# A decoder layer on one core: inverse times scores in column halves, sums of squares in one block, a new order of steps

## The edit

The sums of squares of the eight q and k heads go into one block of 128 columns instead of two: each of four column groups accumulates two products with a constant that puts head e's sum in row e of the group. One transpose in place of two then follows. The product of inverse and scores is made for 64 rows alone, those that are read later, with two heads side by side in the array's column halves; ScalarE copies the result in two instructions in place of one. The lists of steps of all five engines are replaced.

```diff
--- before.py
+++ after.py
@@ -54,7 +54,7 @@
 _at = 0
 for _name, _width in (("ident", P), ("upto", P), ("later", P), ("below", P),
                       ("level", BLK), ("sub_eye", SUB * HALF),
-                      ("iota", NCOL), ("parity", 2), ("row0", 1)):
+                      ("iota", NCOL), ("parity", 2), ("row0", 1), ("pick", 2 * BLK)):
     CONST[_name] = (_at, _at + _width)
     _at += _width
 CONST_COLS = _at
@@ -83,6 +83,7 @@
     put("sub_eye", ((p[:, :, None] // 64 * HALF + j == i) * 1.0).reshape(P, SUB * HALF))
     put("iota", np.tile(np.arange(NCOL)[None, :], (P, 1)))
     put("row0", (p % 32 == 0) * 1.0)
+    put("pick", np.tile((np.arange(2)[:, None] == np.arange(BLK)[None, :]) * 1.0, 1).reshape(1, -1) * np.ones((P, 1)))
     put("parity", (p % 32 // HD == np.arange(2)[None, :]) * 1.0)
     return c

@@ -111,22 +112,25 @@


 ORDER = dict(
-    pe="b_w1@2 b_cT@2 a_qkv3@1 a_qk@1 b_x2T@2 b_v@2 b_router@2 a_vT0@1 b_gu0@2 b_gu1@2 b_gu2@2 a_xT b_gu3@2 a_ba "
-       "b_dn0@2 b_dn1@2 a_qkv0 a_qkv1 b_k@2 a_dec1 a_dec0 b_y1T@2 a_vT1@1 b_q@2 c_s a_kk a_la0@1 a_ss a_la1@1 "
-       "c_pT0 c_pT1 a_st a_lb0@1 a_lb1@1 c_pT2 a_pa@1 c_pT3 a_pb@1 c_R c_pv a_mt@1 c_xo w_cen@1 a_sz0@1 a_sz1@1 "
-       "a_o0@1 c_y2T a_o1@1 c_h a_z0 c_lg c_c0 c_c1 c_wT a_z1 c_spread a_qkv2 b_oT0 c_pj0 b_oT1 c_pj1 b_w0".split(),
-    act="c_c0@3 c_te@3 c_wT@3 c_c1@3 a_z1@1 b_oT0@2 a_qkv2@1 b_oT1@2 b_sum@2 a_mix2@1 b_cT@2 a_qkv3@1 b_x2T@2 "
-       "b_rl@2 a_z0@1 a_sum w_gate@0 b_rt@2 b_sg0@2 a_xT a_mix3@1 b_sg1@2 a_ba a_ln a_seg a_qkv0 a_qkv1 a_dec1 "
-       "b_y1T@2 a_dec0 a_mix0 a_mix1 b_q@2 a_sq c_exp0 a_st w_cen@1 c_exp1 c_exp2 c_exp3 c_pT0 c_pT1 a_zf@1 "
-       "a_zo@1 c_R a_mt@1 a_sz0@1 a_sz1@1 c_y2T a_o0@1 c_h a_o1@1 c_lt".split(),
-    dve="c_gc0@3 c_gc1@3 c_weight@3 a_conv20@1 a_conv21@1 a_conv22@1 c_sum3@3 b_hid@2 c_y3@3 b_x2@2 b_v@2 b_top@2 "
-       "a_u0@1 a_conv30@1 a_conv31@1 a_score@1 a_xn w_gate@0 a_conv32@1 b_act0@2 b_act1@2 b_ys0@2 b_ys1@2 "
-       "a_conv00 a_conv01 b_y1@2 a_conv02 a_conv10 a_conv11 a_conv12 b_k@2 a_zin@1 c_max0 c_max1 a_lower c_max2 "
-       "a_u1@1 a_la0@1 c_max3 a_la1@1 a_ss a_lb0@1 a_lb1@1 w_spread@1 c_pT0 a_pa@1 c_rec c_pT1 a_lt w_cen@1 c_ao "
-       "a_low@1 c_sum2 c_y2 c_lb w_cenT@1 w_out@1 a_core0@1 c_route c_y4@3 a_core1@1".split(),
-    pool="a_osc1@2 c_y2b@3 a_sub0@1 a_sub1@1 c_ln2@3 b_rs@2 c_ln3@3 b_xh@2 a_xr@1 a_sub2@1 a_x w_res@0 b_rd@2 "
-       "b_rt@2 a_ga a_rq@1 a_g b_ln0@2 a_sc w_cen@1 w_pack@1 b_y1b@2 b_mask c_ln1 c_rx a_osc0@1 c_sig".split(),
-    sp="a_in@1 c_out@4 a_w1@1 a_w2@1 b_in a_l1 a_l2".split(),
+    pe="w_cen@2 a_lb1@2 a_vT1@2 c_pT1@3 a_pa@2 c_pT2@3 a_st@1 c_pT3@3 a_pb@2 c_R@3 c_pv@3 a_mt@2 c_xo@3 a_sz0@2 "
+       "a_sz1@2 a_o0@2 c_y2T@3 a_o1@2 c_h@3 a_z0@1 c_lg@3 a_z1@1 c_c0@3 c_wT@3 c_c1@3 c_spread@3 a_qkv2@1 "
+       "c_pj0@3 b_oT0@2 c_pj1@3 b_oT1@2 b_w0@2 b_w1@2 b_cT@2 a_qkv3@1 a_qk@1 b_x2T@2 b_v@2 b_router@2 b_gu0@2 "
+       "a_vT0@1 b_gu1@2 a_xT b_gu2@2 a_ba b_gu3@2 b_dn0@2 b_dn1@2 a_qkv0 a_qkv1 a_dec1 b_y1T@2 a_dec0 b_k@2 "
+       "b_q@2 c_s a_kk a_la0@1 a_ss a_la1@1 a_lb0@1 c_pT0".split(),
+    act="c_c1@3 c_te@3 a_qkv2@1 b_oT0@2 b_oT1@2 w_cen@1 a_mix2@1 b_sum@2 b_cT@2 a_qkv3@1 b_x2T@2 a_z1@1 b_rl@2 "
+       "a_sum b_sg0@2 b_rt@2 a_xT b_sg1@2 a_ba a_z0@1 w_gate@0 a_mix3@1 a_ln a_seg a_qkv0 a_qkv1 b_y1T@2 a_dec1 "
+       "a_dec0 b_q@2 a_mix0 a_mix1 a_sq c_exp0 a_st c_exp1 c_exp2 c_exp3 c_pT0 c_pT1 a_zf@1 a_zo@1 c_R a_mt@1 "
+       "a_sz0@1 a_sz1@1 c_y2T a_o0@1 c_h a_o1@1 c_lt c_c0 c_wT".split(),
+    dve="c_max1@3 a_zin@2 a_lower@1 a_la0@2 c_y4@4 a_la1@2 c_max2@3 c_max3@3 a_lb0@2 a_lb1@2 a_pa@2 c_pT0@3 "
+       "a_u1@2 c_rec@3 a_ss@1 w_spread@2 c_pT1@3 c_ao@3 a_low@2 c_sum2@3 c_y2@3 a_lt@1 c_lb@3 w_cenT@2 c_route@3 "
+       "a_core0@2 a_core1@2 c_gc0@3 c_gc1@3 a_conv20@1 w_out@2 w_cen@1 a_conv21@1 c_weight@3 c_sum3@3 a_conv22@1 "
+       "b_hid@2 c_y3@3 b_x2@2 b_v@2 a_score@1 b_top@2 a_xn a_u0@1 a_conv30@1 b_act0@2 a_conv31@1 a_conv32@1 "
+       "b_act1@2 b_ys0@2 b_ys1@2 w_gate@0 a_conv00 b_y1@2 a_conv01 a_conv02 a_conv10 b_k@2 a_conv11 a_conv12 "
+       "c_max0".split(),
+    pool="b_rd@4 a_sub1@3 b_rt@4 a_ga@2 a_sub2@3 a_g@2 b_ln0@4 b_y1b@4 b_mask@4 a_rq@3 a_sc@2 c_ln1@4 c_rx@4 "
+       "c_y2b@4 w_res@1 w_cen@2 w_pack@0 a_osc0@3 c_sig@4 a_osc1@3 a_sub0@2 c_ln2@4 b_xh@3 b_rs@3 a_xr@2 c_ln3@4 "
+       "a_x@1".split(),
+    sp="b_in@2 c_out@4 a_l1@1 a_l2@1 a_in@1 a_w1@1 a_w2@1".split(),
 )


@@ -217,7 +221,7 @@
         decay = sb("decay", [P, HV, P])
         kkT2 = [sb(f"kkT{i}", [P, HV, P]) for i in range(2)]
         scoreT = sb("scoreT", [P, HV, P])
-        sqk, ssT = acc[:, 0:QK_BLOCKS, :], acc[:, 0:2, :]
+        sqk, ssT = acc[:, 0:QK_BLOCKS, :], acc[:, 0, :]
         diag = sb("diag", [P, HV, BLK])
         zblk = sb("zblk", [P, HV, BLK])
         xblk = sb("xblk", [P, HV, BLK])
@@ -537,15 +541,15 @@
             def a_ss(n):
                 pe.wait_ge(*ba_ok(n))
                 pe.wait_ge(*sq_ok(n))
-                for q in range(4):
-                    last = mm(A[1][32 * q:32 * q + 32, 0:2 * P], ones[:, :], sqk[:, 2 * q:2 * q + 2, :], start=True, stop=True)
+                for e in range(2):
+                    for q in range(4):
+                        last = mm(A[1][32 * q:32 * q + 32, 0:P], con("pick")[:, BLK * e:BLK * e + BLK],
+                                  sqk[:, 2 * q + e, :], start=(e == 0), stop=(e == 1))
                 last.then_inc(ss_ps.sem, 1)

             def a_st(n):
                 pe.wait_ge(*ssT_ok(n))
-                for e in range(2):
-                    last = tr(A[1][:, (2 + e) * P:(3 + e) * P], ssT[:, e, :], ident)
-                last.then_inc(st_ps.sem, 1)
+                tr(A[1][:, 2 * P:3 * P], ssT, ident).then_inc(st_ps.sem, 1)

             def values(n, half):
                 pe.wait_ge(*mixed_ok(n, 3 + half))
@@ -633,8 +637,9 @@
                 pe.wait_ge(*lower_ok(n))
                 pe.wait_ge(*u_ok(n, 1 + half)).then_inc(passed.sem, 1)
                 for b in range(4):
-                    h = 4 * half + b
-                    last = mm(A[1 + half][:, b * P:(b + 1) * P], zfull[:, h, :], scoreT[:, h, :], start=True, stop=True)
+                    h, part = 4 * half + b, (TOP, BOT)[b % 2]
+                    last = mm(A[1 + half][part, b // 2 * P:(b // 2 + 1) * P], zfull[:, h, TOP], scoreT[:, h, :],
+                              start=True, stop=True)
                 last.then_inc(sz_ps.sem, 1)

             def read(n, half):
@@ -905,7 +910,7 @@

             def a_st(n):
                 act.wait_ge(*ss_ps(n))
-                fn(ssT, A[1][:, 0:2 * P].rearrange("p (e t) -> p e t", t=P), ACT.Copy).then_inc(ssT_ok.sem, 1)
+                fn(ssT, A[1][:, 0:P], ACT.Copy).then_inc(ssT_ok.sem, 1)

             def a_ln(n):

@@ -939,7 +944,9 @@

             def score_z(n, half):
                 act.wait_ge(*sz_ps(n, 1 + half))
-                fn(scoreT[TOP, 4 * half:4 * half + 4, :], quad(A[1 + half])[TOP, :, :], ACT.Copy).then_inc(sz_ok.sem, 1)
+                for b, part in enumerate((TOP, BOT)):
+                    last = fn(scoreT[TOP, 4 * half + b:4 * half + 4:2, :], quad(A[1 + half])[part, 0:2, :], ACT.Copy)
+                last.then_inc(sz_ok.sem, 1)

             def read(n, half):
                 act.wait_ge(*o_ps(n, 1 + half))
@@ -1091,7 +1098,7 @@
             def a_ss(n):
                 dve.wait_ge(*st_ps(n))
                 ts(sse[:, :].rearrange("p (q e) -> p q e", e=2),
-                   A[1][:, 2 * P:4 * P].rearrange("p (e q r) -> p q e r", q=4, r=32)[:, :, :, 0], EPS_RMS, None, ALU.add).then_inc(sse_ok.sem, 1)
+                   A[1][:, 2 * P:3 * P].rearrange("p (q r) -> p q r", r=BLK)[:, :, 0:2], EPS_RMS, None, ALU.add).then_inc(sse_ok.sem, 1)

             def values(n, half):
                 if not first(n):
```

## The program it belongs to

```python
q, k, v = split(silu(causal_dwconv(x @ W_qkv)))          # 4 heads q, 4 heads k, 8 heads v, 128 wide
q = q * rsqrt(sum(q * q) + EPS) ; k = k * rsqrt(sum(k * k) + EPS)
def step(S, inp):                                         # the gated delta rule, 512 steps
    S = S * exp(gt)[..., None, None]
    kv = einsum('bhk,bhkv->bhv', kt, S)
    S = S + einsum('bhk,bhv->bhkv', kt, (vt - kv) * bt[..., None])
    return S, einsum('bhk,bhkv->bhv', qt, S)
...
x = layernorm(x + attn(x))        # delta rule, output product, top-2 of 8 experts
x = layernorm(x + xattn(x, ctx))  # 16 heads, softmax over 128 keys
x = layernorm(x + ffn(x))         # 16 columns, the best one weighted
```

## The kernel as it stood

| | |
|---|---|
| Time, median of 3 runs | 2217.8 us (2208.71 to 2221.39) |
| The profiled execution's own span | 2214.6 us |
| TensorE matmuls (PE) busy | 2018.0 us, 91% |
| VectorE (DVE) busy | 1523.5 us, 69% |
| ScalarE (ACT) busy | 1449.3 us, 65% |
| GpSimd (POOL) busy | 1042.2 us, 47% |
| Chain that ended last, by engine | PE 60%, DVE 25%, ACT 7%, issue 4% |
| Mean granted TensorE clock | 0.944 |

### Profiler output for the unedited kernel

One profiled execution on the slowest core, in us unless ns is written; L12 is line 12 of the kernel. 1 busy time (PEld: TensorE's weight loads), 2 busy tenths in 40 slices (PEclk: granted clock), 3 DMA queues, 4 the chain that ended last, 5 costly groups with the idle time before them and its releaser, 6 DMA issues.

```text
span 2214.6 us, 57042 instructions
## 1 busy us (share of the span) xinstructions
PE 2018.0 (91%) x20842; PEld 1712.5 (77%) x20842; DVE 1523.5 (69%) x4652; ACT 1449.3 (65%) x4290; POOL 1042.2 (47%) x2741
## 2 busy tenths in 40 slices
PE   4599999999999999999999999999999999999986
PEld 3477887777887778888778788777888877888774
DVE  3377667777677777776777766777777677777643
ACT  3477666776666776766776666677666677666542
POOL 1544554444454444555444445444445544445421
PEclk7799999999999999999999999999999999999986
DMA  7000010010010011011011011001001101101000
GB/s 235 12 15 12 16 17 11 12 18 15 15 18 14 10 18 17 13 17 18 7 17 17 13 17 17 12 12 18 15 14 17 17 7 17 17 12 17 15 4 5
DMA packets 228214, 43.91 MB, mean 20 GB/s; under 512 B 211776, under 2 KB 225104, under 8 KB 227168
## 3 DMA queue, kind: packets, MB, share of 16 engines
q1 hardware_dynamic: 227936, 40.27, 9.5%
HBM read 29.62 MB, written 10.62 MB: 18 GB/s over the span
## 4 chain that ended last, share of the span: by engine, by line
PE 60%; DVE 25%; ACT 7%; issue 4%; SPq 2%; POOL 2%; DMA 0%; DVEq 0%; POOLq 0%; ACTq 0%
DVE acc L1088 11%; PE bank_b L699 10%; PE bank_b L803 5%; PE bank_a L525 5%; DVE y1p L1217 4%; PE bank_b L707 3%; PE bank_a L512 3%; PE bank_a L637 3%; ACT prob L995 3%; PE bank_a L644 3%; PE bank_a L569 2%; PE bank_b L826 2%; PE bank_b L660 2%; PE bank_b L748 2%; PE bank_b L773 2%
## 5 line engine op out<-in xcount | busy, mean ns | idle before, releaser
L1088 DVE SCALAR_TENSOR_TENSOR acc<-ypad,convw,acc 128x128 f32<-128x128 f32 x1536 | 446.7, 364 | 75.1 <-ACT acc L882 75.1
L1398 POOL TENSOR_TENSOR rqk<-sse,nhalf 128x8 f32<-128x8 f32 x32 | 53.2, 1663 | 469.3 <-DVE sse L1093 469.3
L512 PE MATMUL bank_a<-xnT,wqkvz 128*128 128x128 f32 x2048 | 250.0, 279 | 2.4 <-DVE u L1164 2.4
L512 PEld LDWEIGHTS bank_a<-xnT,wqkvz 128*128 128x128 f32 x2048 | 242.7, 195 | 5.2 <-issue 3.6
L995 ACT ACTIVATE prob<-bank_b,nmax 128x128 f32<-128x128 f32 x512 | 180.1, 394 | 19.9 <-DVE nmax L1238 19.9
L1531 POOL TENSOR_SCALAR lnv<-mv 128x1 f32<-128x1 f32 x128 | 27.7, 217 | 280.6 <-DVE mv L1178 278.2
L1456 POOL TENSOR_TENSOR wsub<-wsub,tsub 128x112 f32<-128x112 f32 (+6 forms) x448 | 141.1, 315 | 35.1
L1453 POOL TENSOR_TENSOR tsub<-lsub,wsub 128x112 f32<-128x112 f32 (+6 forms) x448 | 132.9, 297 | 32.7
L882 ACT ACTIVATE acc<-bank_a,convw 128x128 f32<-128x128 f32 x512 | 145.9, 377 | 0.0
L699 PE MATMUL bank_b<-x2T,wg 128*128 128x128 f32 x1024 | 126.4, 277 | 0.0
L803 PE MATMUL bank_b<-y2T,wc 128*128 128x128 f32 x1024 | 126.2, 283 | 0.0
(11 more groups left out here) (255 smaller groups left out, 5417.3 us busy)
## 6 DMA issues: line engine op xcount, KB each, us to landing
xin<-in_x_dram SPq DMA_DIRECT2D x32, 128.0 KB, 2.1
lower_rows<-diag SPq DMA_DIRECT2D x32, 128.0 KB, 3.0
lsub<-lower_rows SPq DMA_DIRECT2D x128, 32.0 KB, 2.1
zraw<-inverse_rows SPq DMA_DIRECT2D x32, 128.0 KB, 2.5
cin<-in_ctx_dram SPq DMA_DIRECT2D x32, 128.0 KB, 2.6
out_dram<-yout SPq DMA_DIRECT2D x32, 128.0 KB, 2.1
wqkvz<-in_wqkvz_dram SPq DMA_DIRECT2D x6, 512.0 KB, 7.6
inverse_rows<-wsub SPq DMA_DIRECT2D x128, 16.0 KB, 1.9
```

What stands on the lines that cost most here:

```text
L512: last = mm(A[bank][:, b * P:(b + 1) * P], wqkvz[:, c, o:o + P], xnT[:, c, :], start=(c == 0), stop=(c == KC - 1))
L1088: stt(acc[:, c, :], ypad[:, c, k:k + P], convw[:, c, k:k + 1], acc[:, c, :], ALU.mult, ALU.add).then_inc(conv.sem, 1)
```

## Forecast, written ahead of the run

TensorE was taken as the busiest engine, working in order and stopping for others. Gains of 1.2 + 0.2 + 0.1 = 1.5 us a trip, times 32, give 48 us: 2217.8 - 48 is about 2170 us, between 2130 and 2212.

## Measured

Run time went up by 2.5%.

The changed kernel takes 2266.9 us (median of 4 runs, 2261.7 to 2274.0) against 2213.4 us for the kernel before, timed beside it: a ratio of 1.0246, with a 95% interval of 1.0204 to 1.0288. It is slower by some 54 us. The profiled execution spans 2270.1 us. TensorE's matmuls are busy for 1969.0 us, 49 us less than before, so work did go, and waiting more than took its place. TensorE's mean granted clock is not lower than before, 0.959 against 0.944, so the loss does not come from the clock.

The account below looks back on a forecast made before the run.

Parts of the forecast that it names:

- The last taps now finish where the keys did, and the first exponential comes 0.3 us earlier: Convolution taps on VectorE ahead of the softmax: last taps end near 1062.85, so ScalarE's first exponential starts 0.3 us earlier.
- an idle wait among them: Second set of softmax exponentials: no longer stands behind an idle wait for the sum of squares, 0.4 us a trip.
- the diagonal products: VectorE at the softmax's end: moving these products away from there gives an estimated 0.5 us a trip.
- the third convolution group: Convolution: earlier gate product and later SiLU of z may start this group a little sooner, 0.1 us a trip.
- The way to a slower end that the forecast named: Eight taps behind the keys: squares and first exponential 1 us later, some 0.5 us a trip, 2235 us; slower given 0.10.
- Keys ahead of eight taps: VectorE writes the attention's keys about 2.1 us sooner, so TensorE's 1.65 us wait at the scores should nearly go.
- the halved product of inverse and scores: TensorE product in column halves: 2.02 us becomes 1.0 us, but TensorE then waits for y2, so almost nothing gained.
- the transpose saved besides: Sums of squares of the q and k heads: one transpose fewer saves about 0.2 us a trip on TensorE.

## Review

### Why the prediction was wrong

The forecast was 2170 us, faster by 1.5 us in each of 32 trips. The kernel takes 2266.9 us against 2213.4 us before. The main cause is GpSimd's new list, which the forecast did not look at, in two places. The packing of the query and key weights, which waits 44.8 us until all weights are loaded, now stands ahead of the first sample's norm; with the packing, and a first copy of x beside it, moved back and nothing else, the kernel took 2237.4 us, 29.5 us less. And the addition of a bias to y1 (the layer's normed result behind the experts) and the making of the attention's masks now run beside VectorE's convolution taps; with these moved away too it took 2213.1 us, 24 us less again, as long as the kernel before.

- **What was left out of the sum: the start.** The forecast multiplied a gain per trip by 32 and counted nothing for the first trip. The diff shows the step: in GpSimd's new list the packing has lag 0 and the norm lag 1. One line of the timeline at the start, 44.84 us of GpSimd idle until the last weights landed, is worth 30 us of the 54.
- **"The last taps now finish where the keys did, and the first exponential comes 0.3 us earlier": this is the step that failed in the trips.** The last tap ends 25.82 us after the transpose of x2 (the normed input of the experts, transposed once a trip), where the forecast had some 24.06 us: the keys' end at 1062.85 less that transpose at 1038.79 in the trip before the change. Twelve of the taps take 4.06 us in place of the 3.24 us that they take with GpSimd's two steps out of their way, 0.82 us; 0.45 us more is a wait for ScalarE's first scaled copies and 0.26 us one for the scale of y1. Both waits stand behind GpSimd's gates, which the new list ends 0.7 us later in the trip because steps of a substitution stand between their halves; no run moved these steps alone. So the squares of q and k start 2.2 us later than before, and the first exponential of the softmax, which comes right behind them and a table load, 1.6 us later (28.88 against 27.25 us after the transpose of x2, means of 9 and 10 trips). Once begun, the exponentials do run through faster, in 5.86 us in place of 6.88 us; the forecast had counted 0.4 us for an idle wait among them. What it counted for the diagonal products, 0.5 us, and for the third convolution group, 0.1 us, no run separates. The way to a slower end that the forecast named, the first exponential 1 us late through the squares, is near what the trace shows, but it was put down to the order of the keys alone, with 2235 us.
- **"Keys ahead of eight taps come 2.1 us sooner, and TensorE's wait of 1.65 us for them nearly goes."** The keys start 22.61 us after the transpose of x2 in place of 22.92 us, 0.3 us sooner, and the wait falls only from 50.1 to 39.0 us in all trips together. With the masks moved away the keys start 1.15 us sooner than before and the wait falls to 13.6 us, close to the forecast. The order of the keys is a gain: with the keys put behind the taps again, and the packing moved back, the kernel took 2277.1 us, 30 to 40 us more than with the packing moved back alone.
- **"Almost nothing" for the halved product of inverse and scores, because y2, the normed result behind the attention, sets the next step.** The mechanism was right: the product went from 2.02 to 1.09 us, and from its start to the transpose of y2 it takes 2.83 us against 2.87 us before. The size was low, with the transpose saved besides: the two code changes alone took 2193.6 us, 19 us less than before, some 0.6 us a trip where 0.2 us was counted; no run splits this between the two.
- **The hold-up is shown from both sides.** With the old lists and the code changes, only the bias of y1 and the masks moved beside the taps, the kernel took 2275.6 us in place of 2193.6 us. There GpSimd's addition lasts 4.70 us, from the beginning of sixteen taps until 0.6 us after their end, where it lasts 0.73 us alone, and keys and scores wait for the masks behind it. In one of its trips the addition took 0.77 us, and that trip took 65.98 us where the mean is 67.52 us. The taps read two tensors in SBUF, and so does the addition. The Trainium skill, "SBUF — State Buffer", section "Who interferes with whom", says that a VectorE instruction with two SBUF inputs contends with a GpSimd instruction that reads SBUF. The Trainium skill, "SBUF — State Buffer", section "SBUF: two separate sides", says that whichever of the two starts first has the shared ports for its whole instruction, while the other is blocked. The traces agree that one holds the other up: in the changed kernel a tap of 0.34 us lasts 0.82 us, until just behind the addition. But here the addition was held up over a row of sixteen taps, not over one, and in both kernels it starts 0.16 us after the first tap of the row, so who started first does not tell the two outcomes apart; the measurement decides.

What stays open: with both places mended, the new lists take 2213.1 us, and the lists of before with the same code 2193.6 us. With the new lists the squares still come 1.35 us later (25.68 against 24.33 us after the transpose of x2), in part behind the 1.04 us for the keys and the later gates. But the last exponential ends only 0.05 us later (33.90 against 33.85) and the products with the values begin 0.25 us later (36.34 against 36.09), while the trip takes 0.57 us more (65.60 against 65.03): over half of the rest arises behind them. No run splits these 20 us further.

### What to carry to other kernels

When the lists of all engines are replaced, read each list for two things apart from the steady trip: which step first waits for the weights and what stands behind it in the first trip, and what VectorE and GpSimd do at the same moment. Here a GpSimd addition off the critical path, harmless where no taps ran, either slowed VectorE's taps, which read two SBUF operands, or was held up by them once it ran beside them, and what stands behind it, here masks of 1.3 us, became critical. Test a new order one engine at a time with care: the old list of one engine among new lists of the others brought a new wait of its own, 53.6 us in all, and the kernel took 2235.9 us, which told nothing of the masks.

### What the runs showed of the hardware that was not expected

A GpSimd addition of two tensors, 128x256, took 4.70 us beside sixteen back-to-back VectorE taps and 0.73 us without them, and the sixteen taps took 4.28 us, as long as undisturbed. That was so in 59 of the 60 trips of two kernels in which the two ran side by side in this way; in the one other trip the addition took 0.77 us and the second tap 0.81 us. In the changed kernel, where the row has twelve taps and VectorE stands idle for some 0.26 us ahead of the normalization of y1, it was the other way round in all 30 trips: the addition took 0.77 us and twelve taps 4.06 us in place of 3.24 us. The length of the row does not decide it: with the keys put behind the taps again the row has twenty taps, and the addition still took 0.77 us in all 30 trips. Nor does the order of the start: in all of these the addition starts 0.16 us after the first tap of the row, within 0.01 us. What decides which of the two engines gets through was not tried.
